# Residual and second layernorm of a transformer block kept channels-on-partitions

## What was changed

- Wo is split once. It is the stationary operand of O and the attention output is the moving one, so x1 comes out with channels on partitions, 2 channel tiles by 512 tokens. The gate ga is then a scale by partition in X1, the bias term a per-partition addition on GpSimd (PB), and the value bias is added to the attention output (OH, OL) in place of being folded through Wo. The broadcast rows of gates and biases, with the products and the DRAM round trip that made them, are gone.
- The softmax division moves ahead of the transposes: ScalarE multiplies the probabilities in SBUF (PN), after the reciprocal (RP).
- The second layernorm works on chunks of 512 tokens, 8 channel tiles at once, in three buffers. VectorE sums over the channel tiles (R1, every chunk, since R1_POOL is empty), TensorE sums over partitions and spreads the mean with a matrix of 1/1024 (SM), VectorE centres (Z2, every chunk), ScalarE squares (SQ), VectorE adds the squares (SA2), TensorE again (SV), ScalarE makes the reciprocal root as exp(-0.5 ln) (RT2), VectorE multiplies (ZN), ScalarE applies scale and shift (AF) and makes hi (HI2), VectorE lo (LO2).
- The 16 rounds of transposes are gone. F has the weight stationary and h moving; ScalarE reads its PSUM pair with gate and bias (FE), GpSimd adds the residual (FP), and the last tile takes one VectorE operation for each half (FL).
- Output and x1_dram are laid out channels-on-partitions. All five order lists are new.

The diff, cut to its core:

```diff
+    ("SM", (3,), "A", ("F", 0, 0, 1, 1)), ("F", (0, 1, 1, 1, 2), "B", None), ("F", (0, 1, 1, 1, 3), "B", None),
+    ("F", (1, 0, 0, 0, 0), "C", ("W", 1, 3)), ("F", (1, 0, 0, 0, 1), "C", None),
+    ("W", (1, 4), "D", ("F", 0, 1, 1, 0)), ("F", (1, 0, 0, 0, 2), "C", None), ("SV", (3,), "A", ("SM", 3)),
+    ("F", (1, 0, 0, 0, 3), "C", None), ("W", (1, 5), "B", ("F", 0, 1, 1, 1)),
+    ("F", (1, 0, 0, 1, 0), "D", ("W", 1, 4)), ("F", (1, 0, 0, 1, 1), "D", None), ("W", (1, 6), "A", ("SV", 3)),
+    ("F", (1, 0, 0, 1, 2), "D", None), ("F", (1, 0, 0, 1, 3), "D", None), ("SM", (4,), "C", ("F", 1, 0, 0, 0)),
...
+        def sum_ready(eng, n):
+            eng.wait_ge(ld_x1[x_slot(n)], 16 * (n // 3 + 1))
+            if n == 0:
+                eng.wait_ge(k_done, 4 * B)
+                eng.wait_ge(q_done, 4 * B)
+                eng.wait_ge(v_done, 4 * B)
+            else:
+                eng.wait_ge(sum_lo_made, 2 * n)
+
+        def less_mean(eng, ops, n, k):
+            eng.wait_ge(mean2_made, n + 1)
+            zt = z_cols[x_slot(n)][:, 2 * k:2 * k + 2, :]
+            ops.tensor_tensor(zt, zt, spread2[:, :].unsqueeze(1).to_broadcast([P, 2, CHUNK]),
+                              ALU.subtract).then_inc(z2_made, 1)
...
-                    b, j, r = round_of(n)
+                    b, j = n // 2, n % 2
                     if n == 0:
-                        sp.wait_ge(stat_made, QT * B)
-                        sp.wait_ge(z_made, 2 * 4 * B)
+                        sp.wait_ge(k_done, 4 * LAST + 2)
+                        sp.wait_ge(q_done, 4 * LAST + 2)
+                        sp.wait_ge(v_done, 4 * LAST + 2)
+                    elif n == 1:
+                        sp.wait_ge(k_done, 4 * B)
+                        sp.wait_ge(q_done, 4 * B)
+                        sp.wait_ge(v_done, 4 * B)
+                    elif n == 2:
+                        sp.wait_ge(pv_done, 4 * B)
                     else:
-                        sp.wait_ge(h_turned, 2 * n)
+                        sp.wait_ge(f_done, chunk_done(n - 3))
                     for k in range(2):
...
+                elif what == "PB":
+                    b, u = i
+                    pool.wait_ge(ld_xr[u % 2], 16 * (4 * b + u // 2 + 1))
+                    pool.wait_ge(row_cols_made, 1)
+                    xt = xr[:, u % 2, :].rearrange("p (c n) -> p c n", c=2)
+                    c2 = slice(2 * (u % 4), 2 * (u % 4) + 2)
+                    nc.gpsimd.tensor_tensor(xt, xt, row_cols[:, BO_ROW, b, c2].unsqueeze(2).to_broadcast([P, 2, CHUNK]),
+                                            ALU.add).then_inc(residual_made, 1)
...
+                elif what == "FP":
                     b, j, h, p = i
...
+                    n = f_no(b, j, h, p)
...
+                    pool.wait_ge(ld_res[n % RES], 16 * (n // RES + 1))
+                    pool.wait_ge(y_gated, n + 1)
+                    nc.gpsimd.tensor_tensor(res[:, n % RES, :], res[:, n % RES, :], gated[:, n % 2, :],
+                                            ALU.add).then_inc(y_added, 1)
...
+                elif what == "SH":
+                    n, second = i
+                    if second:
+                        act.wait_ge(square_added, 7 * n + 7)
+                    else:
+                        act.wait_ge(sum_made, n + 1)
+                    wait(act, sum_spread, 2 * n + second)
+                    nc.scalar.activation(s_hi[:, :], s_sum[:, :], ACT.Copy).then_inc(sum_hi_made, 1)
+                elif what == "MB":
+                    n = i[0]
+                    act.wait_ge(sum_spread, 2 * n + 1)
+                    if n == 0:
+                        act.wait_ge(mod_turned, MODS - 1)
+                    else:
+                        act.wait_ge(zn_made, 4 * n)
+                    nc.scalar.activation(spread2[:, :], ps[:, 0:CHUNK], ACT.Copy).then_inc(mean2_made, 1)
+                elif what == "SQ":
+                    n, ct = i
+                    act.wait_ge(z2_made, 4 * n + ct // 2 + 1)
+                    if ct >= 2:
+                        act.wait_ge(square_added, 7 * n + max(1, ct - 2))
+                    else:
+                        wait(act, square_added, 7 * n)
+                    nc.scalar.activation(square[:, ct % 2, :], z_cols[x_slot(n)][:, ct, :], ACT.Square).then_inc(squared, 1)
+                elif what == "RT2":
+                    n = i[0]
+                    act.wait_ge(sum_spread, 2 * n + 2)
+                    act.wait_ge(z2_made, 4 * n + 4)
+                    nc.scalar.activation(spread2[:, :], ps[:, 0:CHUNK], ACT.Ln, bias=eps[:, 0:1]).then_inc(log_made, 1)
+                    act.wait_ge(log_made, n + 1)
+                    nc.scalar.activation(spread2[:, :], spread2[:, :], ACT.Exp, scale=-0.5).then_inc(rstd2_made, 1)
                 elif what == "AF":
-                    n, half = i
-                    b, j, r = round_of(n)
-                    act.wait_ge(h_turned, 2 * n + half + 1)
+                    n, ct = i
+                    act.wait_ge(zn_made, 4 * n + ct // 2 + 1)
+                    act.wait_ge(squared, CT * (n + 1))
                     act.wait_ge(mod_made, 4)
-                    for cc in range(4):
-                        ct = 4 * half + cc
-                        part = ps[:, cc * 2 * P:(cc + 1) * 2 * P]
-                        nc.scalar.activation(part, part, ACT.Identity, bias=modT[:, PLACE[SB], b, ct:ct + 1],
-                                             scale=modT[:, PLACE[CB], b, ct:ct + 1]).then_inc(h_affine, 1)
-                    act.wait_ge(h_affine, 4 * (2 * n + half) + 4)
-                    nc.scalar.activation(h_tile(h_hi, n, half), ps[:, :].rearrange("p (c n) -> p c n", c=4),
-                                         ACT.Copy).then_inc(h_hi_made, 1)
+                    zt = z_cols[x_slot(n)][:, ct, :]
+                    nc.scalar.activation(zt, zt, ACT.Identity, bias=modT[:, PLACE[SB], n // 2, ct:ct + 1],
+                                         scale=modT[:, PLACE[CB], n // 2, ct:ct + 1]).then_inc(h_affine, 1)
+                elif what == "HI2":
+                    n, k = i
+                    act.wait_ge(h_affine, CT * n + 2 * k + 2)
+                    if n >= 2:
+                        act.wait_ge(f_done, chunk_done(n - 2))
+                    elif n == 1:
+                        act.wait_ge(pv_done, 4 * B)
+                    c2 = slice(2 * k, 2 * k + 2)
+                    nc.scalar.activation(h_hi[n % 2][:, c2, :], z_cols[x_slot(n)][:, c2, :], ACT.Copy).then_inc(h_hi_made, 1)
...
+                elif what == "PN":
+                    b, t = i
+                    act.wait_ge(r_total_made, QT * b + t + 1)
+                    act.wait_ge(exp_made, QT * b + t + 1)
+                    nc.scalar.activation(probs[:, t % 2, :], probs[:, t % 2, :], ACT.Copy,
+                                         scale=r_total[:, t:t + 1]).then_inc(prob_made, 1)
...
+                elif what == "FE":
+                    b, j, h, p = i
+                    n = f_no(b, j, h, p)
+                    act.wait_ge(row_cols_made, 2)
+                    if is_last(b, j, h, p):
+
+                        act.wait_ge(ld_res[n % RES], 16 * (n // RES + 1))
+                    elif n >= 2:
+                        act.wait_ge(y_added, n - 1)
+                        act.wait_ge(f_done, n + 1)
+                    else:
+                        act.wait_ge(stat_made, QT * B)
+                        act.wait_ge(z_made, 2 * 4 * B)
+                        act.wait_ge(f_done, n + 1)
+                    for c in range(2):
+                        ct = 4 * h + 2 * p + c
+                        cols = slice(c * CHUNK, (c + 1) * CHUNK)
+                        gate, bias = row_cols[:, GB_ROW, b, ct:ct + 1], row_cols[:, BIAS_ROW, b, ct:ct + 1]
+                        if is_last(b, j, h, p):
+                            rt = res[:, n % RES, cols]
+                            ins = nc.scalar.activation(rt, rt, ACT.Identity, bias=bias)
+                        else:
+                            ins = nc.scalar.activation(gated[:, n % 2, cols], ps[:, cols], ACT.Identity, bias=bias, scale=gate)
+                    ins.then_inc(last_biased if is_last(b, j, h, p) else y_gated, 1)
...
+                elif what == "R1":
                     n = i[0]
...
+                    sum_ready(dve, n)
+                    nc.vector.tensor_reduce(s_sum[:, :], z_cols[x_slot(n)][:, :, :].rearrange("p c n -> p n c"), AX_X,
+                                            ALU.add).then_inc(sum_made, 1)
+                elif what == "SL":
+                    n, second = i
+                    if n == 0 and not second:
+                        dve.wait_ge(mod_turned, MODS - 1)
+                        nc.vector.memset(mean_of[:, :].bitcast(F32), 1.0 / H)
+                    dve.wait_ge(sum_hi_made, 2 * n + second + 1)
```

(252 more changed lines are left out.)

342 lines of the change are left out of this document (63 added, 279 removed), and 748 rows, old and new, of tables (ACT_ORDER, DVE_ORDER, PE_ORDER, POOL_ORDER).

## What the kernel has to compute

```python
mod = (silu(c) @ wmod).reshape(4, 6, 1, 1024)          # sa, ca, ga, sb, cb, gb
ga, gb = sign(ga) * max(|ga|, 0.25), sign(gb) * max(|gb|, 0.25)
h = layernorm(x) * (1 + ca) + sa
q, k, v = split(h @ Wqkv + bqkv)                        # 256 channels each
attn = softmax(q @ k.T / sqrt(256))
x = x + ga * ((attn @ v) @ Wo + bo)
h = layernorm(x) * (1 + cb) + sb
x = x + gb * (h @ (weight + lora_B @ lora_A).T + bias)  # lora by sequence
```

## The kernel as it stood

| what | value |
|---|---|
| time of the kernel, median | 1035.38 us |
| span of the profiled execution, first to last instruction | 1032.8 us |
| TensorE (PE) busy | 1007.9 us, 98% |
| VectorE (DVE) busy | 659.0 us, 64% |
| ScalarE (ACT) busy | 312.8 us, 30% |
| GpSimd (POOL) busy | 235.5 us, 23% |
| granted TensorE clock, mean | 0.997 |
| chain that ended last | PE 95%, DMA 2%, DVE 1% |
| ScalarE activation, 128x1024 (w_hi from w_sum) | 1059 ns |
| VectorE add, 128x1024, tile in PSUM (w_sum) | 1208 to 1215 ns |
| VectorE add, 128x1024, both in SBUF (res) | 1692 ns |
| GpSimd add, 128x1024 | 2551 to 2627 ns |

### Its profile

How to read it: one execution, slowest core, us unless ns; L and a number is a source line. 1 busy time by engine, 2 the same in 40 slices (tenths; PEclk the granted TensorE clock), 3 DMA queues, 4 the chain that set the end, 5 groups by cost and what they waited for, 6 DMA issues and landing times.

```text
span 1032.8 us, 13028 instructions
## 1 busy us (share of the span) xinstructions
PE 1007.9 (98%) x5213; PEld 830.4 (80%) x5213; DVE 659.0 (64%) x830; ACT 312.8 (30%) x468; POOL 235.5 (23%) x181
## 2 busy tenths in 40 slices
PE   4999999999999999999999999999999999999996
PEld 3867678889888888889898788888888888888885
DVE  5966767598543685543858557866686687477622
ACT  2424334132431322422253423413441433143300
POOL 0000000423202122020312033343333323232411
PEclk9999999999999999999999999999999999999998
DMA  9997764765104353033344146646562755464321
GB/s 365 404 332 287 262 229 145 282 233 191 49 8 165 114 204 122 1 117 129 142 156 140 47 153 234 229 145 222 190 213 92 249 171 183 137 228 154 113 79 65
DMA packets 54428, 180.23 MB, mean 175 GB/s; under 512 B 5872, under 2 KB 6432, under 8 KB 54368
## 3 DMA queue, kind: packets, MB, share of 16 engines
q1 hardware_dynamic: 45152, 146.33, 41.4%
q0 software_dynamic: 9072, 33.03, 8.5%
q10 hardware_dynamic: 144, 0.03, 0.0%
HBM read 145.72 MB, written 33.64 MB: 174 GB/s over the span
## 4 chain that ended last, share of the span: by engine, by line
PE 95%; DMA 2%; DVE 1%; SPq 1%; ACT 0%; issue 0%; DVEq 0%; ACTq 0%
PE pairA L1420 8%; PE pairA L1421 8%; PE pairA L1422 8%; PE pairD L1420 7%; PE pairD L1421 7%; PE pairD L1422 7%; PE pairC L1420 7%; PE pairC L1421 7%; PE pairC L1422 7%; PE pairB L1420 6%; PE pairB L1422 6%; PE pairB L1421 6%; DMA w_raw<-in_wqkv 2%; PE pairB L1625 1%; PE pairB L1552 1%; PE pairC L1465 1%
## 5 line engine op out<-in xcount | busy, mean ns | idle before, releaser
L956 POOL TENSOR_TENSOR res<-res,row_bc 128x1024 f32<-128x1024 f32 x32 | 83.7, 2627 | 87.7 <-DMA res<-x_dram 79.0
L943 POOL TENSOR_TENSOR xr<-xr,row_bc 128x1024 f32<-128x1024 f32 x32 | 81.4, 2551 | 90.4 <-DMA xr<-in_x 89.9
L1420 PE MATMUL pairD<-w_hi,h_hi 128*128 128x256 f32 (+1 forms) x256 | 87.0, 340 | 0.0
L1421 PE MATMUL pairD<-w_lo,h_hi 128*128 128x256 f32 (+1 forms) x256 | 86.6, 338 | 0.0
L1422 PE MATMUL pairD<-w_hi,h_lo 128*128 128x256 f32 (+1 forms) x256 | 86.3, 337 | 0.0
L948 POOL DMA_DIRECT2D x_dram<-xr x32 | 18.2, 568 | 259.2 <-DVE xr L1326 259.2
L1117 ACT ACTIVATE w_hi<-w_sum 128x1024 fp32r<-128x1024 f32 x32 | 33.9, 1059 | 118.9 <-DVE w_sum L1370 118.6
L1421 PE MATMUL pairA<-w_lo,h_hi 128*128 128x256 f32 (+1 forms) x192 | 65.0, 338 | 0.0
L1420 PE MATMUL pairA<-w_hi,h_hi 128*128 128x256 f32 (+1 forms) x192 | 64.8, 338 | 0.0
L1422 PE MATMUL pairA<-w_hi,h_lo 128*128 128x256 f32 (+1 forms) x192 | 64.8, 337 | 0.0
L1420 PE MATMUL pairC<-w_hi,h_hi 128*128 128x512 f32 x160 | 63.1, 394 | 0.0
(11 more groups left out here) (358 smaller groups left out, 2551.9 us busy)
## 6 DMA issues: line engine op xcount, KB each, us to landing
wm<-in_wmod SPq DMA_DIRECT2D x40, 512.0 KB, 5.6
xr<-in_x SPq DMA_DIRECT2D x34, 512.0 KB, 3.9
z_cols<-in_x_cols SPq DMA_DIRECT2D x32, 512.0 KB, 6.1
x_dram<-xr POOLq DMA_DIRECT2D x32, 512.0 KB, 3.2
xs<-x_dram SPq DMA_DIRECT2D x32, 512.0 KB, 4.4
w2t<-in_w2t SPq DMA_DIRECT2D x32, 512.0 KB, 4.4
res<-x_dram SPq DMA_DIRECT2D x32, 512.0 KB, 6.4
out_y<-res POOLq DMA_DIRECT2D x31, 512.0 KB, 3.2
```

The lines of the kernel that those rows point to most:

```text
L943: nc.gpsimd.tensor_tensor(xt, xt, row_bc[:, :], ALU.add).then_inc(residual_made, 1)
L956: nc.gpsimd.tensor_tensor(rt, rt, row, ALU.add).then_inc(residual2_made, 1)
L1420: nc.tensor.matmul(out, left[0], right[0], start=first, stop=False, skip_group_check=True)
L1421: nc.tensor.matmul(out, left[0], right[1], start=False, stop=False, skip_group_check=True)
```

## On the chip

New time over old: 1.0367, so slower.

The changed kernel takes 1073.38 us (median of 4 runs, 1070.69 to 1076.95) against 1035.43 us before: 3.7% slower, ratio 1.0367 with a 95% interval of 1.0344 to 1.0391. The forecast was 1011 us.

The account below looks back on a forecast made before the run. TensorE was taken to set the time: 1035.4 us less 26.0 us of its work and 0.8 us at the end gives 1008.6 us. With 2.5 us allowed for waits the prediction was 1011 us, range 1005 to 1023 us.

Parts of the forecast that it names:

- What bounds the kernel: Whole kernel: TensorE sets the time, busy 1007.9 of 1032.8 us; only work taken from it, its waits and the tail count.
- The work taken from TensorE: TensorE: transposes and 19 small products go, 32 products of channel sums come at 7.3 us; net -26.0 us.
- the term for the transposes: TensorE, normed residual into channels-on-partitions: removing 256 transposes of 0.12 us each saves 31.0 us.
- The end: Behind the last product: one fused VectorE operation replaces two of 0.70 and 0.69 us and their gap, -0.8 us.
- The waits: TensorE: 2.5 us of new waits in all, mostly at odd chunks' loads and the normalised probabilities.
- an odd chunk: Second layernorm: from load through split takes about 40 us of the 46 us until the chunk's first product; tight.
- 37 us of VectorE per chunk: VectorE, each chunk of 512 tokens: some 37 us of work estimated, against 47 us of TensorE.
- Both fit in sum: Each chunk: some 37 us of VectorE and 29 us of ScalarE fit within 47 us of TensorE.
- The normalised probabilities: Softmax: 32 normalisations on ScalarE, 1.06 us each; one of two main places for the 2.5 us of waits.
- The rival that came nearest: Eight chunks and four softmaxes each make TensorE wait some 3 us: adds 36 us, 1045 us; chance of slower 0.04.
- the sum without waits: Whole kernel: 1035.4 us less 26.8 us of TensorE work and tail gives 1008.6 us if no new waits arise.

## Looking back

### Why the prediction was wrong

**What bounds the kernel: right.** TensorE was busy for 98% of the span before, so what counts is work taken from it and waits given to it. That is how the loss came about: as waits.

**The work taken from TensorE: right in kind, some 3 us too large.** Said were 31.0 us for the 256 transposes and 2.3 us for 19 small products, less 7.3 us for 32 new products, together -26.0 us. With TensorE's gaps and slow stretches subtracted, the traces give -22.8 us for the change and -23.6 us for a version whose elementwise steps in the new layernorm are cut to 8 columns. Part of the difference is the term for the transposes: 31.0 us is their busy time, but a record of 0.27 us overlaps the next, which starts 0.11 us later in the median. From the start of each transpose to the start of the product behind it is 26.4 us in all. The end, one VectorE operation in place of two, was put at -0.8 us and gave -0.8 us (from the start of the last product to the end 9.73 us before and 8.93 us after).

**The waits: wrong, and that decides the sign.** The step that failed is "I allow 2.5 us of waits in all". TensorE's long gaps (what lies between the starts of two products over 0.5 us apart, less the 0.23 us of a product) grew from 9.4 to 54.4 us, by 45.0 us. They are the main cause of the slower kernel. With them came 14.6 us of slower clock, and 45.0 + 14.6 - 22.8 - 0.8 us is the 36 us by which the span of the profiled execution grew, from 1032.8 to 1068.9 us. Behind the gaps stands the chain of dependent steps that makes a chunk of 512 tokens ready for the FFN (load, channel sum, split, sum over partitions, centring, squares, their sum, split, sum over partitions, logarithm and exponential, scaling, affine step, split): it is longer than the time TensorE's fixed order leaves for it. For an odd chunk it was put at about 40 us of 46. For chunk 3 it took 55.8 us from the issue of its load to the first product, for which TensorE waited the last 5.1 us. Shortening the chain gave the time back link by link, with every step, wait and order kept: 1073.4 us as changed, 1053.1 with the channel sum over one tile of eight, 1042.9 with most squares left out too, 1030.3 with centring, scaling and affine step cut as well. At 1030.3 us TensorE was busy for 350.0 of 350.0 us between 650 and 1000 us.

**The size of one link.** The channel sum took 7475 ns for 4096 elements, 1.8 ns each, which it reads 2 KB apart. The prediction did not price it by itself, it stands in its 37 us of VectorE per chunk; the nearest row of the trace before, a reduction over 1024 adjacent columns of PSUM in 1.2 us, would have given about 4.9 us. The same instruction over one tile, 512 elements, took 685 ns, 1.3 ns each, and cutting the sum to it gave back 20.3 us of the time. The Trainium skill, page "SBUF — State Buffer", section "Door 1: The DMA port swizzle", says that accesses to the same 16 bytes run at full bandwidth and each one that crosses to a new line pays; the trace agrees in direction, 1.8 against 1.3 ns, but no run here varied the stride alone.

**"Both fit in sum" was true and the wrong test.** VectorE was busy for 64% of the span, before and after, and for 160.5 of 200 us between 700 and 900 us. That is some 42 us for each chunk, in 53 us, where 37 had been said, and 31 us of ScalarE, where 29 had been said: both still fit. But an engine that takes its steps in a fixed order delays by its longest step whatever stands behind it: in one period the reciprocal root was ready at 766.8 us and its scaling began at 771.7, behind a channel sum of the next chunk and a weight split. In the last attention TensorE waited 4.7 and 3.8 us for splits of the attention's own results that stood behind a channel sum. How much of the loss is this delay and how much the length of the chain was not separated. Moving the sums to GpSimd freed the queue, and the kernel took 1108.0 us, 35 us more than the change; but there the sum took 11 us in place of 7.5, and VectorE's scaling of a chunk that ran beside it 8.35 us in place of 4.62.

**The clock was left out.** Before, TensorE's granted clock stayed at 2.4 GHz until its last product. After, it fell to 1.2 GHz for 41.0 us in all, in seven stretches from 562.6 us on, each beginning in or right behind waits of TensorE. Of these 41.0 us 11.8 lie in gaps that are counted already, so the clock cost half of the other 29.2 us, 14.6 us. The Trainium skill, page "TensorE: Matmul & The Clock Gate", section "Terms", puts the penalty at about the time spent below full clock times the share of pulses left out; with a half that would be an estimate of 20.5 us here, more than the 14.6 us of the trace, since TensorE stood still for part of it. So 45.0 us of waits cost some 60 us of time.

**The normalised probabilities: no cost.** They had been named as one of two places of new waits. With their scaling left out the kernel took 1073.9 us, the same.

**The rival that came nearest.** The slower outcome had been told, 3 us of wait for each of eight chunks and four softmaxes, with a time of 1045 us and a chance of 0.04. The chunks did it, the softmaxes did not, the waits were 45 us and not 36, and each microsecond waited cost a third of a microsecond more in clock. The time was 28 us beyond what it said.

**Open:** at 1030.3 us some 22 us remain above the 1008.6 us of the sum without waits: 13.6 us of gaps and 5.5 us of clock, 17 us of them between 550 and 650 us, where the first two chunks run beside the last softmax, and some 2.4 us of work that TensorE did not lose. Which of the waits starts it was not settled. Nor was it tried to keep the whole layernorm and change the order alone, for example to put the next chunk's channel sum behind the scaling in VectorE's list.

### What to carry to other kernels

Before work moves off a saturated engine into a chain of others, add up that chain from the event that lets it start to the event that needs its end, with each queue's longest step added wherever the chain enters it, and set it against the time the saturated engine has to spend. A busy share says little about it: VectorE's was 64% over the span and 80% where the waits were. A step of several microseconds in a shared in-order queue can count twice, as a link and as a delay of the others. When TensorE had no gaps before, price each new one with the clock it costs: here 45 us of gaps came with 41 us at half clock.
